# End of the pair blocks as one stage: rows normalised on ScalarE, half the shift added early by GpSimd, and a tie-break table made later

### What is the reference?

```python
def _ln(x, g, b, eps=1e-05):
    mu = jnp.mean(x, -1, keepdims=True)
    v = jnp.mean((x - mu) ** 2, -1, keepdims=True)
    return (x - mu) * jax.lax.rsqrt(v + eps) * g + b

def _L1_ffn_ref(x, ...):                       # a "pair block"
    y1 = _ln(x + _mha(x, ...), ln1_g, ln1_b)
    y2 = _ln(y1 + _moe(y1, ...), ln2_g, ln2_b)
    return y2

def _L1_attn_ref(x, ...):
    ...                                        # projections of x, rotary tables cos and sin
    _, top_idx = jax.lax.top_k(index_scores, 32)   # equal scores: the earlier key wins
    ...

x = x + 0.5 * _L0_ffn_ref(_layernorm(x), ...)
x = x + _L0_attn_ref(_layernorm(x), ...)
x = x + 0.5 * _L0_ffn_ref(_layernorm(x), ...)
x = x + 0.5 * _L1_ffn_ref(_layernorm(x), ...)      # pair block d
x = x + _L1_attn_ref(_layernorm(x), ...)           # sparse attention e
x = x + 0.5 * _L1_ffn_ref(_layernorm(x), ...)      # pair block k, the last
return x
```

### What does the change do?

The two steps at the end of a pair block become one, `finish_pair`. ScalarE normalises each tile with the row's factor as its scale and a precomputed `shift` (minus mean times factor) as its bias. GpSimd adds half of `ln2_b` to x from the beginning of the step, while the statistics are taken; VectorE multiplies by half of `ln2_g` and adds to x. The 32 tiles go in five parts, of 4, 4, 8, 8 and 8 tiles, or of 4, 8, 8, 8 and 4 where the result is stored; in block d VectorE takes the statistics of x for each part after its sum, so that the attention's `row_stats` has only the short chain left. `attention_constants` is gone: its loads are issued in the first projection, and its tie-break row is made on GpSimd there, after the last of GpSimd's other work. `add_normed` and the removed lines of `attention_constants` stand above.

```diff
-        row_stats(nc, tag + "u", g.stats, mean, [(rstd, LN_EPS, True)], z)
-        add_normed(nc, tag + "f", g, z, mean, rstd, x, out)
+        finish_pair(nc, tag + "f", g, z, x, out)
+
+
+def finish_pair(nc, tag, g, z, x, out=None):
+
+    w = g.w2
+    SIZES = (4, 4, 8, 8, 8) if out is None else (4, 8, 8, 8, 4)
+    PARTS = len(SIZES)
+    STARTS = [sum(SIZES[:q]) for q in range(PARTS)]
+    with Scope(nc, tag) as s:
+        mean, diff, var, arg, root, rstd, shift = (
+            s.sb(n, [P, TILES]) for n in ("mean", "diff", "var", "arg", "root", "rstd", "shift"))
+        half_scale, half_shift = s.sb("half_scale", [P, D]), s.sb("half_shift", [P, D])
+        vdone, arg_ready, root_ready, shift_ready = (
+            s.sem(n) for n in ("vdone", "arg_ready", "root_ready", "shift_ready"))
+        halved, shifted, centred, scaled, added, stored = (
+            s.sem(n) for n in ("halved", "shifted", "centred", "scaled", "added", "stored"))
+        block = s.block()
+
+        def part(buf, q):
+
+            return buf[:, STARTS[q]:STARTS[q] + SIZES[q], :]
+
+        def wide(row, q):
+
+            return row.unsqueeze(1).to_broadcast([P, SIZES[q], D])
+
+        @block.vector
+        def _(dve):
+            link = Chain(dve, vdone)
+            for t in range(TILES):
+                last = nc.vector.bn_stats(g.stats[:, t, :], z[:, t, :])
+            link(last)
+            ...
+            nc.vector.tensor_scalar(arg[:, :], var[:, :], LN_EPS, None, ALU.add).then_inc(arg_ready, 1)
+            dve.wait_ge(root_ready, 1)
+            link(nc.vector.reciprocal(rstd[:, :], root[:, :]))
+                ...
+            nc.vector.scalar_tensor_tensor(shift[:, :], mean[:, :], -1.0, rstd[:, :], ALU.mult, ALU.mult).then_inc(shift_ready, 1)
+
+            def scale(q):
+                dve.wait_ge(centred, q + 1)
+                nc.vector.tensor_tensor(part(z, q), part(z, q), wide(half_scale[:, :], q), ALU.mult).then_inc(scaled, 1)
+
+            def add(q):
+                dve.wait_ge(scaled, q + 1)
+                dve.wait_ge(shifted, q + 1)
+                nc.vector.tensor_tensor(part(x, q), part(x, q), part(z, q), ALU.add).then_inc(added, 1)
+
+            def stats(q):
+                dve.wait_ge(added, q + 1)
+                for t in range(STARTS[q], STARTS[q] + SIZES[q]):
+                    nc.vector.bn_stats(g.stats[:, t, :], x[:, t, :])
+
+            dve.wait_ge(halved, 2)
+            for q in range(PARTS):
+                scale(q)
+                if q >= 1:
+                    add(q - 1)
+                if q >= 2 and out is None:
+                    stats(q - 2)
+            add(PARTS - 1)
+            if out is None:
+                stats(PARTS - 2)
+                stats(PARTS - 1)
+
+        @block.gpsimd
+        def _(pool):
+            nc.gpsimd.tensor_scalar(half_scale[:, :], w["ln2_g"], 0.5, None, ALU.mult).then_inc(halved, 1)
+            nc.gpsimd.tensor_scalar(half_shift[:, :], w["ln2_b"], 0.5, None, ALU.mult).then_inc(halved, 1)
+            pool.wait_ge(halved, 2)
+            for q in range(PARTS):
+                nc.gpsimd.tensor_tensor(part(x, q), part(x, q), wide(half_shift[:, :], q), ALU.add).then_inc(shifted, 1)
+
+        @block.scalar
+        def _(act):
+            act.wait_ge(arg_ready, 1)
+            nc.scalar.activation(root[:, :], arg[:, :], ACT.Sqrt).then_inc(root_ready, 1)
+            act.wait_ge(shift_ready, 1)
+            for q in range(PARTS):
+                for t in range(STARTS[q], STARTS[q] + SIZES[q]):
+                    last = nc.scalar.activation(z[:, t, :], z[:, t, :], ACT.Identity, bias=shift[:, t:t + 1], scale=rstd[:, t:t + 1])
+                last.then_inc(centred, 1)
+
+        if out is not None:
+            @block.sync
+            def _(sp):
+                for q in range(PARTS):
+                    sp.wait_ge(added, q + 1)
+                    sp.dma_start(part(out.rearrange("b (t p) d -> p (b t) d", p=P), q), part(x, q)).then_inc(stored, 16)
+                sp.wait_ge(stored, 16 * PARTS)
...
-def add_normed(nc, tag, g, z, mean, rstd, x, out=None):
...
-        row_stats(nc, tag + "s", g.stats, mean, [(rstd, LN_EPS, True)], x)
+        row_stats(nc, tag + "s", g.stats, mean, [(rstd, LN_EPS, True)])
...
-        attention_constants(nc, tag + "t", g)
...
-def attention_constants(nc, tag, g):
...
+        counted = s.sem("counted")
...
         @block.vector
         def _(dve):
+            if b == 0:
+                dve.wait_ge(g.pack_in[3], 16)
...
+        @block.sync
+        def _(sp):
+            if b == 0:
+                for table, source in ((g.cos, g.angles[0]), (g.sin, g.angles[1])):
+                    sp.dma_start(table[:, :], source).then_inc(g.tables_in, 16)
+
         @block.gpsimd
         def _(pool):
+            if b == 0:
+                pool.wait_ge(g.pack_in[3], 16)
             pool.wait_ge(w_high_kept, 1)
             nc.gpsimd.tensor_tensor(w_low[:, :], w["qk_iqk"], w_high[:, :].bitcast(F32), ALU.subtract).then_inc(w_split, 1)
             with pool.Fori(0, QUARTERS) as u:
 
                 pool.wait_ge(normalized.sem, normalized.ready(u))
                 nc.gpsimd.tensor_tensor(btiles(x, b, u), btiles(x, b, u), w["o_b"].unsqueeze(1).to_broadcast([P, TPG, D]), ALU.add)
+            if b == 0:
+
+                nc.gpsimd.iota(g.tiebreak[:, :], pattern=[[1, SEQ]], base=1, channel_multiplier=0,
+                               allow_small_or_imprecise_dtypes=True).then_inc(counted, 1)
+                pool.wait_ge(counted, 1)
+                nc.gpsimd.tensor_scalar(g.tiebreak[:, :], g.tiebreak[:, :], -TIE, None, ALU.mult)
 
         @block.tensor
         def _(pe):
+            if b == 0:
+                pe.wait_ge(g.pack_in[3], 16)
             pe.sem_inc(transposed.sem, 2)
             pe.sem_inc(weighed.sem, 2)
 
...
         @block.scalar
         def _(act):
+            if b == 0:
+                act.wait_ge(g.pack_in[3], 16)
```

More of the change, by code:

```diff
@@ L1580, in pair_moe @@
             experts_top1(nc, tag + "e", g, yt, wt, wtt, z)
-        row_stats(nc, tag + "u", g.stats, mean, [(rstd, LN_EPS, True)], z)
-        add_normed(nc, tag + "f", g, z, mean, rstd, x, out)
+        finish_pair(nc, tag + "f", g, z, x, out)
[23 more added lines that the diff above has]
+            link(last)
+            nc.vector.tensor_tensor(mean[:, :], g.stats[:, :, 1], g.stats[:, :, 4], ALU.add).then_inc(vdone, 1)
+            nc.vector.tensor_tensor(diff[:, :], g.stats[:, :, 1], g.stats[:, :, 4], ALU.subtract).then_inc(vdone, 1)
+            nc.vector.tensor_tensor(var[:, :], g.stats[:, :, 2], g.stats[:, :, 5], ALU.add).then_inc(vdone, 1)
+            link.n += 3
+            dve.wait_ge(vdone, link.n)
+            link(nc.vector.tensor_scalar(mean[:, :], mean[:, :], 0.5, None, ALU.mult))
+            link(nc.vector.scalar_tensor_tensor(diff[:, :], diff[:, :], 0.25, diff[:, :], ALU.mult, ALU.mult))
+            link(nc.vector.scalar_tensor_tensor(var[:, :], var[:, :], 1.0 / D, diff[:, :], ALU.mult, ALU.add))
+            nc.vector.tensor_scalar(arg[:, :], var[:, :], LN_EPS, None, ALU.add).then_inc(arg_ready, 1)
+            dve.wait_ge(root_ready, 1)
+            link(nc.vector.reciprocal(rstd[:, :], root[:, :]))
+            link(nc.vector.tensor_tensor(root[:, :], rstd[:, :], rstd[:, :], ALU.mult))
+            link(nc.vector.tensor_tensor(root[:, :], root[:, :], arg[:, :], ALU.mult))
+            link(nc.vector.tensor_scalar(root[:, :], root[:, :], -0.5, 1.5, ALU.mult, ALU.add))
+            link(nc.vector.tensor_tensor(rstd[:, :], rstd[:, :], root[:, :], ALU.mult))
+            nc.vector.scalar_tensor_tensor(shift[:, :], mean[:, :], -1.0, rstd[:, :], ALU.mult, ALU.mult).then_inc(shift_ready, 1)
[44 more added lines that the diff above has]
+                sp.wait_ge(stored, 16 * PARTS)
```

### What did one profiled run look like?

The page is one execution under the profiler, slowest core; times in us unless marked ns, Lnnn a source line. Parts: engine busy times, 40 slices in busy tenths (PEclk is TensorE's granted clock), DMA queues, the critical chain, the costliest instruction groups (busy, mean ns, idle before and its releaser), DMA issues. The chain is left out here.

```text
span 2280.6 us, 27515 instructions
## 1 busy us (share of the span) xinstructions
PE 1561.8 (68%) x6887; PEld 1090.1 (48%) x6887; DVE 1618.9 (71%) x4121; ACT 1082.0 (47%) x1608; POOL 923.6 (40%) x773
## 2 busy tenths in 40 slices
PE   3779963858574995557237788857677888867481
PEld 3357751324432774355135556536455665554450
DVE  5327847476621784777976999998559999966688
ACT  2315643553231663225215778846247787743261
POOL 1555760140055576205524354433134544512163
PEclk9979986879687998768679999988889999988595
DMA  7212316000012232100000000000000000000001
GB/s 270 111 63 82 100 56 241 1 0 0 1 38 79 66 99 67 61 1 1 0 37 1 0 0 0 0 0 0 1 1 0 0 0 0 0 0 1 1 0 37
DMA packets 36380, 80.68 MB, mean 35 GB/s; under 512 B 13264, under 2 KB 17360, under 8 KB 35664
## 3 DMA queue, kind: packets, MB, share of 16 engines
q1 hardware_dynamic: 25936, 56.61, 7.0%
q0 software_dynamic: 9216, 19.02, 2.6%
q10 hardware_dynamic: 1152, 4.19, 0.5%
HBM read 39.64 MB, written 40.14 MB: 35 GB/s over the span
## 5 line engine op out<-in xcount | busy, mean ns | idle before, releaser
L2553 PE MATMUL ea_p_s<-e_ikt,ea_iqs 128*128 128x512 f32 x1024 | 283.4, 419 | 53.8 <-ACT ea_relu L2628 46.6
L2628 ACT ACTIVATE ea_relu<-ea_p_s 128x1024 f32<-128x1024 f32 x256 | 251.2, 1027 | 92.6 <-PE ea_p_s L2553 85.4
L2499 POOL TENSOR_TENSOR ea_relu<-ea_relu,e_tiebreak 128x1024 f32<-128x1024 f32 x64 | 150.7, 2375 | 252.5 <-ACT ea_relu L2634 252.5
L2553 PEld LDWEIGHTS ea_p_s<-e_ikt,ea_iqs 128*128 128x128 f32 x1024 | 183.6, 191 | 137.5 <-ACT ea_relu L2628 79.7
L2714 DVE MAX8 ea_cand<-ea_score 128x8 f32<-128x64 f32 x1024 | 180.9, 264 | 7.7 <-DVE ea_score L2707 7.7
L2506 POOL TENSOR_TENSOR ea_relu<-ea_relu 128x1024 f32<-128x1024 f32 x64 | 150.4, 2372 | 0.6 <-ACT ea_relu L2634 0.6
L2559 PE MATMUL ea_p_l<-e_kt,ea_qs 128*128 128x512 f32 x256 | 123.2, 605 | 39.8 <-DVE g_x L2777 39.8
L2634 ACT ACTIVATE ea_relu<-ea_relu,ea_first_weights 128x1024 f32<-128x1024 f32 x128 | 140.0, 1149 | 0.2 <-POOL ea_first_weights L2489 0.2
L2573 PE MATMUL ea_p_l<-ea_probt,e_v 128*128 128x128 f32 x1024 | 126.8, 284 | 7.4 <-ACT ea_probt L2645 7.4
L2567 PE MATMUL ea_p_l<-g_ident,ea_prob 128*128 128x128 f32 x512 | 74.2, 307 | 83.3 <-ACT ea_prob L2638 83.3
L2573 PEld LDWEIGHTS ea_p_l<-ea_probt,e_v 128*128 128x128 f32 x1024 | 121.3, 198 | 18.2 <-ACT ea_probt L2645 17.9
(11 more groups left out here) (712 smaller groups left out, 4357.0 us busy)
## 6 DMA issues: line engine op xcount, KB each, us to landing
x_slots<-early_zeros SPq DMA_DIRECT2D x16, 650.0 KB, 7.0
y_rows<-early_zeros SPq DMA_DIRECT2D x16, 512.0 KB, 7.9
ae_rows<-x_slots SPq DMA_DIRECT2D x8, 650.0 KB, 5.5
ce_rows<-x_slots SPq DMA_DIRECT2D x8, 650.0 KB, 5.3
ae_weights<-w_top SPq DMA_DIRECT2D x16, 256.0 KB, 2.9
ce_weights<-w_top SPq DMA_DIRECT2D x16, 256.0 KB, 2.8
af_w1t<-w1t_top SPq DMA_DIRECT2D x1, 2048.0 KB, 8.7
af_w<-w_top SPq DMA_DIRECT2D x1, 2048.0 KB, 13.7
```

Source lines behind the costliest of these rows:

```text
L2499: nc.gpsimd.tensor_tensor(part, part, tiebreak[:, half * HALF:(half + 1) * HALF], ALU.add).then_inc(pooled.sem, 1)
L2553: last = nc.tensor.matmul(p_s[:, k % 2, c * GROUP:(c + 1) * GROUP], iqs[:, h, :], ikt[:, part, at:at + GROUP], start=(part == 0), stop=(pa ...
L2628: nc.scalar.activation(relu[:, k, :], p_s[:, k % 2, :], ACT.Relu).then_inc(rectified.sem, 1)
```

### How long did it take before?

| | before |
|---|---|
| time, median of 3 runs (range) | 2282.61 us (2280.46 to 2282.95) |
| profiled execution, its own time | 2282.45 us |
| span of the profiled execution | 2280.6 us |
| VectorE, TensorE, ScalarE, GpSimd busy | 71%, 68%, 47%, 40% of the span |
| 1110.0 to 1156.0 us (end of block d, statistics of x): busy | VectorE 43.11, GpSimd 12.26, ScalarE 1.74, TensorE 0.00 us |
| 1156.0 to 1164.6 us (tables and tie-break): busy | GpSimd 7.22, ScalarE 0.50, VectorE and TensorE 0.00 us |
| 2240.4 to 2280.6 us (end of block k): busy | VectorE 34.53, GpSimd 12.25, ScalarE 1.51, TensorE 0.00 us |
| first normalising row operation of block k starts | 2250.21 us |
| normalising one tile on VectorE, mean of 32 (block k) | 402 ns |
| product with `ln2_g` on GpSimd, eight tiles, mean of 4 (block k) | 3064 ns |
| adding `ln2_b` on VectorE, eight tiles, mean of 4 (block k) | 1212 ns |
| half the result added to x on VectorE, eight tiles, mean of 4 (block k) | 2747 ns |
| statistics of 32 tiles on VectorE, start to end (block k) | 6.29 us |

### What did the forecast say?

VectorE was taken to set both pair-block ends. Savings of 34.7 us, less 2 per block, 2 at the later tie-break and 1.2 for hand-offs, left 27.5: 2255 us predicted, range 2246 to 2263.

### Faster or slower?

The edit saved 0.7% of the run time.

| | before | after |
|---|---|---|
| time, median of 4 runs each (range) | 2281.53 us (2277.70 to 2282.95) | 2264.46 us (2261.79 to 2268.60) |
| ratio, 95% interval | | 0.993 (0.9913 to 0.9947) |
| span of the profiled execution | 2280.6 us | 2266.8 us |

What follows compares the result with a forecast made beforehand.

Steps and rivals of the forecast that it cites:

- the predicted mechanism: Ends of both pair blocks: row operations move from VectorE to ScalarE, leaving VectorE a product and sum, 9.8 us in all.
- the step ahead of the projection: Ahead of the first projection: the tie-break, ending 8.1 us after the short chain, leaves the path; about 8 us saved.
- the sums beside GpSimd's adds: End of each pair block: the short chain meets the last GpSimd adds; 2 us per block given back.
- the two ends: Ends of the first and last pair blocks: 13.7 and 13.0 us saved, before 2 us per block given back.
- ScalarE's rows: Ends of both pair blocks: ScalarE takes 0.285 us per 128x128 row operation, so 9.1 us for 32.
- the later tie-break: First projection: GpSimd has room for it, though one long instruction may hold VectorE; 2 us given back.
- The other side of the forecast: Block ends: SBUF rows of some 0.8 us, statistics wholly held up, 5.4 at the tie-break: 2312 us; chance of slower 0.01.

### Why the gain came, and why it was smaller than predicted

**What made the kernel faster.** The measured 17.1 us are 7.5 us at the end of block d, 8.05 us for the tables and the tie-break that no longer stand ahead of the projection, and 5.35 us at the end of block k, 20.9 in all by the two traces, less 4.6 us that the projection lost: 16.3. (In that trace untouched code took 2.5 us more, so that its span is only 13.8 us shorter; this part varies by itself.) The gain of the ends has the predicted mechanism: ScalarE normalises, and VectorE, which had been held by its own row operations and by GpSimd, is left with a product and a sum of 1.22 us for eight tiles. VectorE's busy time fell from 40.80 to 29.20 us in the end of block d and from 34.53 to 22.93 us in that of block k. This is read from the traces; no run put the rows back on VectorE.

**Right: the step ahead of the projection.** The loads of the tables and the tie-break were to leave the path, for about 8 us, and the stretch fell from 12.05 to 4.00 us. The forecast allowed 2 us for VectorE waiting beside the moved tie-break; in the changed kernel's trace the operation beside it takes its usual 0.69 us.

**Wrong in size: the sums beside GpSimd's adds.** The prediction gave 2 us in each block to the short chain behind the statistics meeting the last adds, since it took adds and statistics with chain as about equally long. The adds ended at 1126.75 us, but the statistics had ended at 1121.7: the chain stood in the adds, not behind them. Its first three sums read two operands from SBUF and each waited out an add or what was left of one, 0.47, 2.37 and 2.38 us for work of 0.21, and the rest of the chain came only after the last add. With the adds left out the first ScalarE row came 4.6 us earlier in each block, and the kernel took 2253.35 us, 11.1 less. This is the largest part of the shortfall, though not by much: 9.1 us of the two ends, where 4 had been allowed. With the adds begun only after the row factors, the sums took 0.21 us again, but VectorE's products and sums then waited, and of the 4.6 us 0.8 and 1.9 were kept. The Trainium skill, "SBUF — State Buffer", section "Who interferes with whom", says that a VectorE instruction with two SBUF inputs contends with a GpSimd instruction that reads SBUF, and that one with a single SBUF input does not, outside VectorE's 2-port modes. For the adds the trace agrees on both: the statistics, with one input, kept 6.29 us beside the adds, and the sums with two did not keep their 0.21. For the moved tie-break it does not: GpSimd's operation of 5.37 us reads SBUF too, and a VectorE operation with two SBUF inputs beside it took its usual 0.69 us, and 1.15 us in another trace. Why the one holds VectorE and the other hardly does is not shown.

**Wrong in size: ScalarE's rows.** The prediction took 285 ns for a row, from 128x128 rows of ScalarE that are scaled and carry no bias, and so 9.1 us for 32. They took 388 ns, 12.42 us. With the bias taken away in block k alone a row took 296 ns and the end of that block 2.56 us less. The step that failed was the price, taken from a row with one per-row operand where the new one has two. That the rest of the price nearly held is luck: the 285 was the mean over a group of four overlapping rows, which follow each other at 258 ns, and the new rows without the bias follow each other at 293. The Trainium skill, "ScalarE: Activation LUTs", section "What ACT_TABLE_LOAD costs", puts each further per-partition pointer operand at about 93 ns; the trace agrees (479 ns against 386, from start to end). With the longer rows the last sum of block k came 15.6 us after the first row instead of the predicted 13.1, and without the bias 13.0; block d's next statistics ended 20.6 us after its first row instead of 19.

**Not foreseen: the projection gave part back.** The prediction put nothing for it. TensorE's 188 products in it took 48.02 us at a granted clock of 0.80, before 43.00 at 0.89, and the projection 4.6 us more. A useless step of GpSimd put ahead of it, with all moved work left where the change has it, brought the length back to 59.15 us and the clock to 0.92, and the kernel to 2267.75 us, 3.3 above the changed one for a step 8.07 longer. So in the traced executions TensorE's lower clock, not the moved loads or the tie-break, took back a part of what the shorter pause saved. What is shown is that the seven traces fall into two groups, 58.5 to 59.8 us after a pause of 59 us or more and 62.9 to 64.4 after 51 or less. It is not shown that the length of the pause decides, and three traces against four may also fall so by chance: the group after shorter pauses has no order of its own (46 us gave 62.9, 51 gave 64.4), and the later rises and falls of the clock lie at other places in most of the traces. With the loads and the tie-break put back as a step of their own ahead of the projection, the trace also showed 58.5 us, but the median of seven runs was 2273.47, 9.0 above the changed kernel, as if nothing were given back; six of these seven ran at a lower mean clock (0.861 to 0.864) than the traced one (0.867). How much the clock takes in a typical execution stays open between 0 and 5 us.

**The sum.** Forecast 27.5 us. The two ends fell short by about 3.5 and 5 us (some 11 and 10.4 forecast, 7.5 and 5.35 measured): the waiting sums took 2.6 us more than allowed in each, the longer rows 1.6 and 2.5, and the last store, from the last sum to the end, took 5.15 us instead of 4.33. The step ahead of the projection kept the 2 us that had been set aside for the later tie-break, and the projection took 4.6.

**The other side of the forecast** was that rows of 0.8 us and wholly held statistics would make the kernel slower. Neither came: a row was 0.39 us, and the statistics ran undisturbed.

### What carries over to other kernels?

Before work is put on GpSimd "beside" VectorE, look not at the long VectorE operations there but at every small one with two operands in SBUF: each can wait for a whole GpSimd instruction, as the sums beside the adds did (2.37 us for 0.21), and a serial chain of them pays several times. Price an operation by a row of the same operand form, not only of the same shape, and by the step from row to row in a long group, not by the mean over a short one. And when a pause ahead of a TensorE stage is shortened, read that stage's granted clock in more than one trace before the saved time is counted.

### What did the runs show of the hardware?

A single tiny VectorE sum can cost an add's length: 2.37 us for 128x32. GpSimd and VectorE took turns there, one instruction each: five adds took 9.38 us beside the statistics and the small sums, and 10.75 us when begun late, beside VectorE's products. Not every such pair does so: beside a GpSimd operation on 128x2048 of 5.37 us a VectorE operation with two SBUF inputs took 0.69 us in one trace and 1.15 in another.

TensorE's granted clock moved several times within one 60 us stage whose work was the same. In the three traces with the longer pause the stage's first 5.0 to 5.2 us were all at 0.50, and the next 2 us nearly all at 2.4 GHz (0.95 to 0.99); in three of the other four the first 9.5 to 10.4 us were at 0.50, in the fourth only the first 4.7. In the changed kernel it stayed at 0.50, the 1.2 GHz level, for the first 9 us, was mostly at 2.4 GHz for the next 7, in which TensorE was busy 5.16 of 7.00 us, and then fell again (columns: stretch, length, busy us and count of PE, PEld, DVE, ACT, POOL, granted TensorE clock, DMA share, GB/s):

```profile
1157.80:1167.00 9.20, 8.36 (x31) 7.36 (x32) 4.21 (x9) 1.20 (x3) 2.18 (x2) 0.50 0.27 114
1167.00:1174.00 7.00, 5.16 (x18) 3.19 (x16) 5.64 (x8) 3.61 (x6) 0.00 (x0) 0.92 0.00 0
1174.00:1182.00 8.00, 7.15 (x27) 6.14 (x28) 4.37 (x11) 0.69 (x1) 1.09 (x1) 0.55 0.01 2
```
